# Ternary weights of a gated FFN, cast to 2-byte floats by the loading DMA instead of by ScalarE

**Profile.** The page is one execution under the profiler, slowest core; times in us unless marked ns, Lnnn a source line. Parts: engine busy times, 40 slices in busy tenths (PEclk is TensorE's granted clock), DMA queues, the critical chain, the costliest instruction groups (busy, mean ns, idle before and its releaser), DMA issues.

```text
span 397.3 us, 5070 instructions
## 1 busy us (share of the span) xinstructions
PE 382.7 (96%) x2028; PEld 194.5 (49%) x2028; DVE 225.5 (57%) x427; ACT 151.7 (38%) x254; POOL 85.7 (22%) x79
## 2 busy tenths in 40 slices
PE   9969997799999999999999999999999999999995
PEld 9624453354544446454544445454454446454444
DVE  4523638467845437578674435668765343665545
ACT  2365684663402333642222332553121333545101
POOL 0022231122201341222200332232200333223200
PEclk9998999999999999999999999999999999999999
DMA  8846344510122000000113000000011000000011
GB/s 260 271 136 220 108 128 165 156 42 2 53 81 79 1 2 0 2 0 0 54 53 107 2 0 2 1 2 0 0 54 53 2 1 2 0 0 2 0 53 54
DMA packets 14727, 21.31 MB, mean 54 GB/s; under 512 B 1392, under 2 KB 9328, under 8 KB 14704
## 3 DMA queue, kind: packets, MB, share of 16 engines
q1 hardware_dynamic: 14272, 20.98, 16.1%
q10 hardware_dynamic: 432, 0.02, 0.1%
HBM read 16.79 MB, written 4.19 MB: 53 GB/s over the span
## 4 chain that ended last, share of the span: by engine, by line
PE 85%; ACT 9%; DVE 5%; issue 1%; POOL 0%; ACTq 0%; DVEq 0%; POOLq 0%
PE psum L776 40%; PE psum L869 24%; PE psum L876 3%; PE psum L814 2%; DVE hidden L634 2%; PE psum L834 2%; DVE gate_act L629 2%; ACT gate_act L410 1%; PE psum L755 1%; PE psum L794 1%; PE psum L793 1%; PE psum L798 1%; ACT hid_hi L413 1%; ACT down_w L342 1%; ACT up_w L342 1%; PE psum L844 1%
## 5 line engine op out<-in xcount | busy, mean ns | idle before, releaser
L310 POOL TENSOR_TENSOR hid_lo<-hidden,hid_hi 128x512 f16<-128x512 f32 x56 | 65.6, 1171 | 256.3 <-ACT hid_hi L413 256.3
L629 DVE SCALAR_TENSOR_TENSOR gate_act<-gate_act,psum 128x512 f32<-128x512 f32 x56 | 38.5, 688 | 87.5 <-ACT gate_act L410 86.8
L869 PE MATMUL psum<-down_w,hid_hi 128*128 128x512 f16 (+1 forms) x238 | 85.8, 367 | 0.0
L869 PE MATMUL psum<-down_w,hid_lo 128*128 128x512 f16 (+1 forms) x238 | 85.7, 366 | 0.0
L413 ACT ACTIVATE hid_hi<-hidden 128x512 f16<-128x512 f32 x56 | 35.4, 632 | 88.8 <-DVE hidden L634 88.8
L776 PE MATMUL psum<-xn_hi,gate_w 128*128 128x512 f16 x224 | 58.0, 379 | 5.8 <-ACT up_w L342 5.2
L776 PE MATMUL psum<-xn_hi,up_w 128*128 128x512 f16 x224 | 58.4, 384 | 0.0
L776 PE MATMUL psum<-xn_lo,gate_w 128*128 128x512 f16 x224 | 58.3, 382 | 0.0
L776 PE MATMUL psum<-xn_lo,up_w 128*128 128x512 f16 x224 | 57.8, 381 | 0.0
L410 ACT ACTIVATE gate_act<-psum,tanh_scale 128x512 f32<-128x512 f32 x56 | 38.5, 687 | 48.6 <-PE psum L776 48.6
L418 ACT ACTIVATE probs<-probs 128x512 f32<-128x512 f32 (+1 forms) x17 | 10.3, 607 | 91.2 <-DVE probs L644 91.2
(11 more groups left out here) (121 smaller groups left out, 417.2 us busy)
## 6 DMA issues: line engine op xcount, KB each, us to landing
x_sb<-in_x SPq DMA_DIRECT2D x16, 256.0 KB, 2.9
out<-out_sb SPq DMA_DIRECT2D x15, 256.0 KB, 2.0
w_stage<-in_gate_t SPq DMA_DIRECT2D x7, 512.0 KB, 4.1
w_stage<-in_up_t SPq DMA_DIRECT2D x7, 512.0 KB, 5.3
w_stage<-in_down_t SPq DMA_DIRECT2D x8, 448.0 KB, 4.1
wqkv_sb<-in_wqkv SPq DMA_DIRECT2D x2, 384.0 KB, 7.5
wo_sb<-in_wo SPq DMA_DIRECT2D x1, 256.0 KB, 8.3
bo_row<-in_bo SPq DMA_DIRECT2D x1, 256.0 KB, 5.7
```

The costliest lines, as they stand in the source:

```text
L310: nc.gpsimd.tensor_tensor(hid_lo[:, c, :], hidden[:, c % 2, :], hid_hi[:, c, :], ALU.subtract).then_inc(lo_made, 1)
L629: nc.vector.scalar_tensor_tensor(out=gate_act[:, c % 2, :], in0=gate_act[:, c % 2, :], scalar=1.0, in1=gate_bank(c), op0=ALU.add, op1=ALU. ...
L869: last = nc.tensor.matmul(down_bank(n, lo, hi), half[:, c, bass.ts(t, P)], down_w[:, c, lo:hi], start=(c == 0 and half is hid_hi), stop=(c ...
```

**Old kernel.**

| what | value |
|---|---|
| median of 3 runs | 398.88 us (398.4 to 398.93) |
| profiled execution, its own time | 399.16 us |
| span of the profiled execution | 397.3 us |
| granted TensorE clock, mean | 0.995 |
| PE busy | 382.7 us (96%) |
| DVE busy | 225.5 us (57%) |
| ACT busy | 151.7 us (38%) |
| POOL busy | 85.7 us (22%) |
| HBM read, written | 16.79 MB, 4.19 MB |

**Reference program.**

```python
xn = layernorm(x)
# attention, one head of width 128
q, k, v = split(xn @ Wqkv + bqkv)
s = softmax(q @ k.T / sqrt(128)) @ v @ Wo + bo
# gated FFN
gate_out = xn @ (gate_t * gate_s[:, None]).T
up_out   = xn @ (up_t * up_s[:, None]).T
hidden   = silu(gate_out) * up_out
ffn      = hidden @ (down_t * down_s[:, None]).T
out = x + s * silu(ffn)
```

**Patch.** The three ternary weight arrays are loaded by DMAs that GpSimd issues, from int32 in HBM straight into the f16 arrays. The staging buffers, their semaphores and the 22 casts on ScalarE go. Gate and up come in eight groups (one chunk, one chunk, then six pairs), down in four loads; GpSimd issues all 20 ahead of its first arithmetic, after a wait for the second x tile. SyncE's loads of the attention weights wait for the first gate group, those of the second batch's x for the fourth. TensorE waits for the gate and the up group of a chunk apart. ScalarE's one-off work on the attention weights moves from behind the high half of a chunk's `hidden` to between the chunk's tanh and that high half.

```diff
@@ -50,14 +50,10 @@
         return TT * b
 
 
-
-    GROUPS = [("gu", 0), ("gu", 1), ("gu", 2), ("gu", 3), ("down", 0), ("gu", 4), ("down", 1), ("gu", 5),
-              ("down", 2), ("gu", 6), ("down", 3)]
-    CAST_SLOTS = [-1, 0, 2, 4, 5, 6, 6, 8, 9, 10, 12]
-    STAGES = 4
-
-    def casts_for_chunk(c):
-        return 2 * (GROUPS.index(("gu", c // 2)) + 1)
+    GROUPS = [(0, 1), (1, 2)] + [(c, c + 2) for c in range(2, FC, 2)]
+
+    def group_of(c):
+        return [lo <= c < hi for lo, hi in GROUPS].index(True)
 
     with ExitStack() as ctx:
         def sb(name, shape, dt):
@@ -93,7 +89,6 @@
         ones = sb("ones", [P, P], F32)
         junk_h = sb("junk_h", [P, FC], F16)
 
-        w_stage = sb("w_stage", [P, STAGES, 2 * H], I32)
         gate_w = sb("gate_w", [P, HC, FF], F16)
         up_w = sb("up_w", [P, HC, FF], F16)
         down_w = sb("down_w", [P, FC, H], F16)
@@ -159,7 +154,9 @@
         WARM_BANK = psum[:, 6, 0:P]
 
         x_loaded = [[sem(f"x_loaded{n}_{t}") for t in range(TT)] for n in range(2)]
-        w_loaded = [sem(f"w_loaded{n}") for n in range(STAGES)]
+        gate_loaded = [sem(f"gate_loaded{g}") for g in range(len(GROUPS))]
+        up_loaded = [sem(f"up_loaded{g}") for g in range(len(GROUPS))]
+        down_loaded = sem("down_loaded")
         wqkv_loaded = [sem(f"wqkv_loaded{n}") for n in range(2)]
         wo_loaded = sem("wo_loaded")
         bqkv_loaded = sem("bqkv_loaded")
@@ -184,7 +181,6 @@
         gu_scale_made = sem("gu_scale_made")
         scales_made = sem("scales_made")
         rows_made = sem("rows_made")
-        w_cast = sem("w_cast")
 
         ln_step = sem("ln_step")
         xn_made = sem("xn_made")
@@ -244,37 +240,18 @@
             def load_x(b, t):
                 sp.dma_start(x_sb[:, b % 2, t, :], x_tiles[b, t]).then_inc(x_loaded[b % 2][t], 16)
 
-            def load_weights(g):
-                kind, k = GROUPS[g]
-                if g >= 2:
-
-                    sp.wait_ge(w_cast, 2 * (g - 1))
-                for i in range(2):
-                    s = (2 * g + i) % STAGES
-                    if kind == "gu":
-                        rows = (gate_rows, up_rows)[i][:, :, bass.ts(k, 2 * P)]
-                        dst = w_stage[:, s, :].rearrange("p (c f) -> p c f", c=HC)
-                    else:
-                        rows = down_t[k][:, bass.ts(i, FF // 2)]
-                        dst = w_stage[:, s, 0:FF // 2]
-                    sp.dma_start(dst, rows).then_inc(w_loaded[s], 16)
-
             for t in range(TT):
                 load_x(0, t)
-            load_weights(0)
+            sp.wait_ge(gate_loaded[0], 16)
             for n in range(2):
                 sp.dma_start(wqkv_sb[:, bass.ts(n, HC // 2)], wqkv_rows[:, bass.ts(n, HC // 2)]).then_inc(
                     wqkv_loaded[n], 16)
-            load_weights(1)
             sp.dma_start(wo_sb[:], wo).then_inc(wo_loaded, 16)
-            load_weights(2)
-            load_weights(3)
+            sp.wait_ge(gate_loaded[3], 16)
             for t in range(TT):
                 load_x(1, t)
             sp.dma_start(bo_row[:], bo.to_broadcast([P, H])).then_inc(rows_loaded, 16)
             sp.dma_start(half_down_s[:], down_s.to_broadcast([P, H])).then_inc(rows_loaded, 16)
-            for g in range(4, len(GROUPS)):
-                load_weights(g)
 
             for b in range(B):
                 for n, (t, lo, hi) in enumerate(pieces(b)):
@@ -293,6 +270,20 @@
             pool.wait_ge(identity_made, 1)
             nc.gpsimd.affine_select(out=identity[:], in_=identity[:], compare_op=ALU.not_equal, fill=1.0,
                                     base=0, pattern=[[-1, P]], channel_multiplier=1).then_inc(identity_made, 1)
+
+            def load_gate_up(g):
+                lo, hi = GROUPS[g]
+                cols = slice(lo * P, hi * P)
+                pool.dma_start(gate_w[:, :, cols], gate_rows[:, :, cols]).then_inc(gate_loaded[g], 16)
+                pool.dma_start(up_w[:, :, cols], up_rows[:, :, cols]).then_inc(up_loaded[g], 16)
+
+
+            pool.wait_ge(x_loaded[0][1], 16)
+            for g in range(len(GROUPS)):
+                load_gate_up(g)
+            for k in range(B):
+                pool.dma_start(down_w[:, :, bass.ts(k, H // B)],
+                               down_t[k].rearrange("p (c h) -> p c h", c=FC)).then_inc(down_loaded, 16)
 
             def take_qk_lo(b, n):
                 pool.wait_ge(qk_hi_made, b * 2 + (n + 1))
@@ -327,19 +318,6 @@
                 for j in range(HC):
                     act.wait_ge(xt_full, b * HC + (j + 1))
                     nc.scalar.activation(xn_hi[:, b % 2, j, :], bank(j), ACT.Copy).then_inc(xhi_made, 1)
-
-            def cast_weights(g):
-                kind, k = GROUPS[g]
-                for i in range(2):
-                    s, use = (2 * g + i) % STAGES, (2 * g + i) // STAGES
-                    act.wait_ge(w_loaded[s], 16 * (use + 1))
-                    if kind == "gu":
-                        dst = (gate_w, up_w)[i][:, :, bass.ts(k, 2 * P)]
-                        src = w_stage[:, s, :].rearrange("p (c f) -> p c f", c=HC)
-                    else:
-                        dst = down_w[:, bass.ts(i, FC // 2), bass.ts(k, H // B)]
-                        src = w_stage[:, s, 0:FF // 2].rearrange("p (c h) -> p c h", c=FC // 2)
-                    nc.scalar.activation(dst, src, ACT.Copy).then_inc(w_cast, 1)
 
             def take_squares():
                 junk = probs[:].rearrange("p t s -> p (t s)")
@@ -405,10 +383,12 @@
                     nc.scalar.activation(attn[:, t, :], wo_bank(t), ACT.Copy,
                                          scale=attn_scale[:]).then_inc(attn_read, 1)
 
-            def gate_chunk(b, c):
+            def gate_tanh(b, c):
                 act.wait_ge(gu_full, b * FC + (c + 1))
                 nc.scalar.activation(gate_act[:, c % 2, :], gate_bank(c), ACT.Tanh,
                                      scale=tanh_scale[:, c:c + 1]).then_inc(gtanh_made, 1)
+
+            def take_hidden_hi(b, c):
                 act.wait_ge(hidden_made, b * FC + (c + 1))
                 nc.scalar.activation(hid_hi[:, c, :], hidden[:, c % 2, :], ACT.Copy).then_inc(hi_made, 1)
 
@@ -424,17 +404,14 @@
             act.wait_ge(gu_scale_made, 1)
             nc.scalar.activation(junk_h[:], gu_scale[:], ACT.Square,
                                  accum_out=square_parts[:, 2:3]).then_inc(gu_square_made, 1)
-            cast_weights(0)
             take_xn_hi(0, first_xt_bank)
             act.wait_ge(scales_made, 2)
 
             for b in range(B):
                 for c in range(FC):
-                    gate_chunk(b, c)
+                    gate_tanh(b, c)
+
                     if b == 0:
-                        for g in range(1, len(GROUPS)):
-                            if CAST_SLOTS[g] == c:
-                                cast_weights(g)
                         if c == 1:
                             take_squares()
                         if c == 3:
@@ -445,6 +422,7 @@
                         if c == 5:
                             nc.scalar.activation(wo_hi[:], wo_sb[:], ACT.Copy,
                                                  scale=w_scale[:, 1:2]).then_inc(wo_hi_made, 1)
+                    take_hidden_hi(b, c)
                     if c == Q_SLOT:
                         evacuate_q(b)
                     if c == K_SLOT:
@@ -758,15 +736,15 @@
 
             def gate_chunk(b, c):
                 n = b % 2
-                if b == 0:
-                    pe.wait_ge(w_cast, casts_for_chunk(c))
                 if c == 0 and b:
 
                     pe.wait_ge(attn_done, b * HT)
                 if b == 0 and c == 1:
 
                     pe.wait_ge(gu_norm_step, 1)
-                for bank, w in ((gate_bank(c), gate_w), (up_bank(c), up_w)):
+                for bank, w, loaded in ((gate_bank(c), gate_w, gate_loaded), (up_bank(c), up_w, up_loaded)):
+                    if b == 0:
+                        pe.wait_ge(loaded[group_of(c)], 16)
                     if c >= 2:
                         pe.wait_ge(gact_made if w is gate_w else hidden_made, b * FC + (c - 1))
                     for half, made in ((xn_hi, xhi_made), (xn_lo, xlo_made)):
@@ -859,7 +837,7 @@
             def down_tile(b, n):
                 t, lo, hi = pieces(b)[n]
                 if b == 0 and n == 0:
-                    pe.wait_ge(w_cast, 2 * len(GROUPS))
+                    pe.wait_ge(down_loaded, 16 * B)
                 if n >= 2:
                     pe.wait_ge(halfy_made, pieces_before(b) + n - 1)
                 for c in range(FC):
```

**Estimate beforehand.** TensorE, busy 96% of the span, was taken to bound the kernel. Of the first batch's 11.7 us extra, 2 us were kept for attention-weight work, giving 398.9 - 9.7 = 389.2 us, range 386.5 to 407.

**After the run.** Run time went down by 2.6%.

The changed kernel takes 388.23 us (median of 4 runs, 388.01 to 388.85) against 398.64 for the kernel before: a ratio of 0.9742, 95% interval 0.9729 to 0.9754, or 10.4 us less. The spans of the two profiled executions are 397.3 and 387.0 us, 10.3 apart.

What follows compares the result with a forecast made beforehand.

Steps and rivals of the forecast that it cites:

- the first batch's extra over the second: Gate and up stage: 74.9 us in the first batch against 63.2 in the second; the 11.7 us difference is the ceiling.
- The casts stand in TensorE's path: First batch's gate and up stage: ScalarE spends 0.95 us casting a gate block ahead of a tanh, on the chain of waits.
- a wait costs clock as well: First batch's gate and up stage: 16 matmuls took 5.17 us against 3.45, losing 1.7 us at lower clock after a wait.
- About 2 us of that extra stay: First batch's gate and up stage: 2 us kept for the attention weights' squares, norm and splits.
- The sum: Whole kernel: 398.9 - 9.7 = 389.2 us, if the weights arrive in time.
- The weights arrive in time: First stage's loads: half a megabyte lands in 4.1 us; two loads needed per 6.9 us of matmuls, with slack.
- GpSimd's twenty issues: Before GpSimd's first high-half subtraction: from about 4.5 us, 20 load issues may take 24 us, 1.2 each, before TensorE stalls.
- The strongest way to the other side: Issues of 2 us or more delay GpSimd's subtraction to 45 us; TensorE stalls some 15; near 405 us; slower: chance 0.28.

**Why the prediction was right: the casts' ScalarE time, and a little more than forecast.**

The main cause is ScalarE's time. The 22 casts of the weights stood on ScalarE ahead of tanhs and evacuations that TensorE waited for; giving ScalarE copies of their sizes again, with no engine waiting for their data, brought the changed kernel from 388.23 back to 395.34 us, 7.1 of the 10.4 us won (6.6 of 11.4 by the length of the first batch's gate and up stage in the profiles).

- *TensorE bounds the kernel, and only the first batch's extra over the second, 11.7 us, can be won.* Right. The first batch's gate and up stage fell from 74.9 to 63.5 us, and the second batch's stayed at 63.2.
- *The casts stand in TensorE's path, ahead of a tanh, and a wait costs clock as well.* Right. TensorE's waits in that stage, 8.7 us, are gone, and between 30 and 40 us the granted clock is 1.00 where it was 0.83.
- *About 2 us of that extra stay, for one-off work on the attention weights.* This is the term that was mis-sized. Of the stage's extra, 0.3 us stayed (63.5 against 63.2). The forecast did not price the new order of ScalarE's work, which puts the squares and splits where ScalarE waited for `hidden` anyway. With the casts gone but the old order kept, the kernel takes 390.28 us, and its stage keeps 66.0 - 63.2 = 2.8 us; there the 2 us would have been about right. The order alone, with the casts kept, gave 2.0 us (398.52 to 396.49; 3.4 by the length of the stage).
- *The sum: 11.7 less 2, or 9.7 us won.* Measured were 10.4. From the kernel before the steps are: the order 2.0 us (396.49), the loading without staging 1.2 (395.34, which is not settled), ScalarE's cast time 7.1 (388.23). That the sum is only 0.7 us off is partly luck: in the profiles the stage won 11.4 us, and 1.2 of them went to a later start of the stage that the forecast knew nothing of.
- *The weights arrive in time.* Right, though not for the reason given: a load of two chunks was expected to land in about the 4.1 us that a staged load took, and took 15.0 (gate) and 16.6 us (up) at the median, but it was issued long ahead, and TensorE waits for no load.
- *GpSimd's twenty issues may take 24 us before TensorE stalls.* They took 16.2 us, 0.73 each for gate and up and 1.07 for down, and GpSimd then idled 3.09 us. No row had priced an issue, so this outcome was a bet and not worked out. The strongest way to the other side, issues of 2 us or more that keep GpSimd from its first subtraction until 45 us and cost TensorE some 15 us, was real in kind: with the gate and up loads cut in four, 64 instead of 16, GpSimd issued until 42.5 us, TensorE stood still 12.0 us, and the kernel took 402.74. Since 42.5 - 12.0 is 30.5, an estimate of the margin in the changed kernel is 30.5 - 20.7, some 10 us of issuing; from the first issue at 4.5 us that makes 26 us, near the 24 forecast.

The Trainium skill (DMA: Bandwidth & Descriptors, Anatomy of one DMA) counts descriptor generation as a small, variable part of a DMA's fixed cost, and says that its increments show only with many descriptors. The trace agrees that rows add little, but an issue of few rows holds GpSimd too: 0.53 us for 128 rows (runs of consecutive values in one load), 0.73 for 512, 1.07 for 1792.

**What to carry to other kernels.**

What casts of resident weights cost can lie outside the waits for them: here most of it (7.1 us) came back with copies that nobody waited for. Look for what stands behind them in the same engine's queue, and compare the first pass of a loop with a later one for the ceiling. A cast in a GpSimd-issued load moves that work to the DMA, at a price in GpSimd time; add up the issues (here 0.73 us each) and hold them against the first moment at which another engine needs GpSimd. One-off work goes where its engine waits anyway, here between the tanh and the high half that depends on VectorE.

**What the runs showed of the hardware.**

VectorE's scaling of x (`xn`, 128x512 float32) took 0.54 us a tile in the kernel before, and up to 0.82 in the changed one, where GpSimd was issuing loads of 512 rows at the time:

```profile
L493 DVE TENSOR_SCALAR xn<-x_sb,mean,rstd x4: 559/820/821, 10.3 to 12.2; 128x512 f32<-128x512 f32 x4
```

GpSimd's issues kept their pace of 0.73 us meanwhile. The kernel with only the order of ScalarE's work changed, which issues no loads from GpSimd, shows 0.54 again. But so does the kernel with 64 gate and up loads, where GpSimd issued loads of 128 rows without a pause through the same tiles (541, 544 and 593 ns at least, median and most). So issuing as such is not enough, and what in the larger issues slows VectorE is not shown. The four tiles take 2.79 us together instead of 1.91, and it cost nothing here, as TensorE's warm-up ended later still (13.78 against 13.05 us). The Trainium skill (SBUF — State Buffer, Who interferes with whom) says that a VectorE operation of this kind can contend with GpSimd for a shared port pair, and that the one that issues first then blocks the other fully. The trace agrees with a collision for the issues of 512 rows, where VectorE paid up to 0.28 us a tile, and shows none for those of 128; it does not show that the ports were the cause.

The 88 warm-up rows at the start ended between 12.57 and 13.97 us in kernels whose TensorE program is the same up to there, as the rise to the full matmul rate came earlier or later: the changed kernel got 11 of them through between 4 and 6 us, the kernel before 19, with a granted clock of 1.00 shown for both. That moves single profiles by over a microsecond, so a stage is better compared by its own length.
